# Loading rotary tables whole, and moving one half's output projection and norm into the attention stage

**Profiler page.** One profiled execution on the slowest core, in us unless ns is written; L12 is line 12 of the kernel. 1 busy time (PEld: TensorE's weight loads), 2 busy tenths in 40 slices (PEclk: granted clock), 3 DMA queues, 4 the chain that ended last, 5 costly groups with the idle time before them and its releaser, 6 DMA issues. The chain is left out here.

```text
span 414.2 us, 6768 instructions; the slowest of 8 cores (411.1 to 414.2 us)
## 1 busy us (share of the span) xinstructions
PE 363.4 (88%) x2562; PEld 211.3 (51%) x2562; DVE 260.0 (63%) x460; ACT 250.5 (60%) x479; POOL 76.2 (18%) x96
## 2 busy tenths in 40 slices
PE   7978799999999999999887795789999999958761
PEld 2344233333333333333216654579999999956330
DVE  0698989899999999995000433445433655792336
ACT  1289258888888888889990252544455357712432
POOL 5221100010103024101012113322223241412000
PEclk9999969999999999999995998799999999985865
DMA  6000084100000010000000000000000000000000
GB/s 168 0 0 2 2 245 133 50 28 2 28 4 26 5 28 4 26 5 28 3 28 0 2 0 0 2 0 2 2 1 2 0 2 2 0 0 2 1 0 25
DMA packets 10040, 8.88 MB, mean 21 GB/s; under 512 B 4648, under 2 KB 7368, under 8 KB 9880
## 3 DMA queue, kind: packets, MB, share of 16 engines
q1 hardware_dynamic: 9688, 8.36, 7.1%
q10 hardware_dynamic: 320, 0.10, 0.2%
HBM read 7.95 MB, written 0.32 MB: 20 GB/s over the span
## 5 line engine op out<-in xcount | busy, mean ns | idle before, releaser
L436 DVE TENSOR_REDUCE b_half_max<-b_max_ps 128x2 f32<-128x1024 f32 x128 | 151.1, 1216 | 12.4 <-PE b_max_ps L496 12.2
L377 ACT ACTIVATE b_early<-b_score_ps 128x512 f32<-128x512 f32 x232 | 127.2, 609 | 24.9 <-PE b_score_ps L608 16.5
L496 PE MATMUL b_max_ps<-b_k,b_q 64*128 64x512 f32 x256 | 82.8, 460 | 4.3 <-DVE b_half_max L436 3.4
L608 PE MATMUL b_score_ps<-b_q,b_k 64*128 64x512 f32 x232 | 85.8, 452 | 0.3 <-DMA b_q<-b_shift_t 0.3
L548 PE MATMUL b_out_ps<-b_early,b_v 128*9 128x256 f32 (+1 forms) x888 | 76.8, 418 | 4.7 <-ACT b_early L377 2.7
L608 PEld LDWEIGHTS b_score_ps<-b_q,b_k 64*128 64x128 f32 x232 | 36.0, 188 | 53.2 <-ACT b_early L377 44.6
L496 PEld LDWEIGHTS b_max_ps<-b_k,b_q 64*128 64x128 f32 x256 | 33.9, 187 | 13.6 <-DVE b_half_max L436 8.9
L548 PEld LDWEIGHTS b_out_ps<-b_early,b_v 128*9 128x9 f32 x888 | 13.2, 88 | 46.1 <-ACT b_early L377 20.9
L283 POOL TENSOR_TENSOR held_attended<-b_outs,a_xt 128x512 f32<-128x512 f32 x7 | 8.9, 1277 | 147.1 <-DMA a_xt<-inverse_rows 147.1
L988 ACT ACTIVATE d_qkv<-d_ps 128x256 f32<-128x256 f32 x32 | 11.9, 382 | 29.7 <-DVE d_by_sin L1061 29.7
L1149 DVE SCALAR_TENSOR_TENSOR d_state<-d_state,held_keep,d_ps 128x512 f32<-128x512 f32 x14 | 10.5, 748 | 30.6 <-PE d_ps L1226 29.6
(11 more groups left out here) (180 smaller groups left out, 531.1 us busy)
## 6 DMA issues: line engine op xcount, KB each, us to landing
a_xt<-inverse_rows SPq DMA_DIRECT2D x7, 256.0 KB
b_wqkv<-in_wqkv SPq DMA_DIRECT2D x1, 1536.0 KB, 9.0
a_xt<-in_xT SPq DMA_DIRECT2D x2, 256.0 KB, 4.6
b_q<-b_shift_t SPq DMA_DIRECT2D x32, 4.0 KB
held_w<-in_w SPq DMA_DIRECT2D x2, 256.0 KB, 8.3
held_residual<-in_x SPq DMA_DIRECT2D x1, 512.0 KB, 4.3
a_w<-in_w SPq DMA_DIRECT2D x2, 128.0 KB, 3.8
b_early<-in_cos SPq DMA_DIRECT2D x1, 256.0 KB, 6.1
```

The costliest lines, as they stand in the source:

```text
L377: nc.scalar.activation(probs[:, n % PROBS], scores_of(n), ACT.Exp, scale=float(1.0 / np.sqrt(np.float32(HD)))).then_inc(probs_ready, 1)
L436: nc.vector.tensor_reduce(half_max[:, u % 2, qb, keys, at - 1:at + 1], max_ps[:, bank - 1:bank + 1], AX.X, ALU.max).then_inc(max_read, 1)
L496: nc.tensor.matmul(max_ps[:, m % MAX_BANKS], q[rows_of(hh), pair_of(j, hh), first:first + P], k_[rows_of(hh), pair_of(j, hh), keys * N:(ke ...
L608: nc.tensor.matmul(scores_of(n), k_[rows_of(h), pair_of(j, h), kb * P:(kb + 1) * P], q[rows_of(h), pair_of(j, h), half * N:(half + 1) * N] ...
```

**Starting point.**

| What | Value |
|---|---|
| Time, median of 3 runs | 416.39 us (415.95 to 416.74) |
| The profiled execution: its own time / its span | 415.97 us / 414.2 us |
| Busy share of TensorE / VectorE / ScalarE / GpSimd | 88% / 63% / 60% / 18% |
| Maxima on VectorE (L436), 128 instructions | 151.1 us busy |
| Granted TensorE clock, 200 to 213 us | 1.00 |
| Granted TensorE clock, 213 to 222 us | 0.83 |
| Granted TensorE clock, 222 to 231 us | 0.60 |
| Granted TensorE clock, 231 to 256 us | 1.00 |

**Reference program.**

```python
q = x @ wq.T + bq; k = x @ wk.T + bk; v = x @ wv.T + bv     # 16 heads of 8
q = q * cos + rotate_half(q) * sin                          # same for k
attn = softmax(q @ k.T / sqrt(8))
x = layernorm(x + (attn @ v) @ wo.T + bo)
x = layernorm(x + relu(x @ W1 + b1) @ W2 + b2)              # 128 -> 512 -> 128
```

**Patch.** The tables' first half is loaded whole on the same queue as inputs and weights, with the identity behind it; the spreading matmuls, the copies on ScalarE and the two small loads go. In the attention's last stretch the scores use two of the four banks of the maxima, where they used four; a third bank takes the output projection of the first-worked token half, one chunk of 128 tokens behind the value products of each of four tile groups, and the fourth the transposes of its normed result. VectorE adds the residual and norms beside the last unit, ScalarE takes the root and copies the transposed half. The feed-forward block then starts with that half's hidden matmuls, and projects the other half behind them.

```diff
     ALONE = (UNITS - 1) * STEPS - 8
+    TAIL_BANKS, PROJECT_AT = 2, ALONE + 2 * GH
...
+        wo_ps, turn_ps = max_ps[:, 2], max_ps[:, 3]
...
         # score_bank
-                return (n - ALONE) % (MAX_BANKS + BANKS)
+                return (n - ALONE) % (TAIL_BANKS + BANKS)
...
         # sync
-            sp.dma_start(cos[:, N:2 * N], io["cos0"][:, N:2 * N]).then_inc(cos_loaded, 16)
-            sp.dma_start(sin[:, N:2 * N], io["sin0"][:, N:2 * N]).then_inc(sin_loaded, 16)
+            for k in range(2):
+                sp.dma_start(cos[:, k * N:(k + 1) * N], io["cos0"][:, k * N:(k + 1) * N]).then_inc(cos_loaded[k], 16)
+                sp.dma_start(sin[:, k * N:(k + 1) * N], io["sin0"][:, k * N:(k + 1) * N]).then_inc(sin_loaded[k], 16)
+                if k == 0:
+                    sp.dma_start(identf[:], io["ident"]).then_inc(ident_loaded, 16)
...
         # gpsimd, unit 5
+                    nc.gpsimd.tensor_tensor(xb, held["residual"][:, 1], held["bo"][:].rearrange("p (c d) -> p c d", c=CPT), ALU.add).then_inc(xb_ready, 1)
...
         # scalar
-            act.dma_start(identf[:], io["ident"]).then_inc(ident_loaded, 16)
-            for table, rows in enumerate((io["cos0"], io["sin0"])):
-                act.dma_start(table_rows[table], rows[::HEADS, 0:N]).then_inc(rows_loaded, 16)
...
-            for table in range(2):
-                read_table(table)
...
+            act.wait_ge(eps_set, 1)
+            act.wait_ge(stats_ready, 1)
+            nc.scalar.activation(deviation[:], mean_var[:, :, 1], ACT.Sqrt, bias=eps[:, 0:1]).then_inc(deviation_ready, 1)
             read_out(UNITS - 1)
+            act.wait_ge(x1_turned, 1)
+            nc.scalar.activation(x1t[:, 0], turn_ps, ACT.Copy)
...
         # vector
             invert(UNITS - 2)
+            dve.wait_ge(wo_done, CPT)
+            dve.wait_ge(xb_ready, 1)
+            nc.vector.tensor_tensor(y1, wo_ps.rearrange("p (c d) -> p c d", c=CPT), xb, ALU.add).then_inc(y_ready, 1)
+            dve.wait_ge(y_ready, 1)
+            norm_stats(nc.vector, y1, stats, mean_var, stats_chain, Count(), stats_ready, passed)
+            dve.wait_ge(deviation_ready, 1)
+            norm_apply(nc.vector, y1, lambda c: x1[:, 0, c:c + 1], deviation[:], inverse[:], mean_var, norm_chain, Count(), normed)
...
         # tensor
+            def project_first(c):
+                if c == 0:
+                    pe.wait_ge(consts_loaded, (len(later) + 1) * 16)
+                    pe.wait_ge(attended_ready, GROUPS)
+                for j in range(GROUPS):
+                    done = nc.tensor.matmul(wo_ps[:, c * P:(c + 1) * P], attended[:, j, c * P:(c + 1) * P], held["woT"][:, j],
+                                            start=(j == 0), stop=(j == GROUPS - 1))
+                done.then_inc(wo_done, 1)
+            def turn_first():
+                pe.wait_ge(normed, 1)
+                for c in range(CPT):
+                    done = nc.tensor.transpose(turn_ps[:, c * P:(c + 1) * P], x1[:, 0, c], identf[:])
+                done.then_inc(x1_turned, 1)
...
-            for table in range(2):
-                nc.tensor.matmul(score_ps[:, table], spread[:], table_rows[table], start=True, stop=True).then_inc(tables_spread, 1)
...
                                 apply(*before, 0)
+                                if 0 <= n - PROJECT_AT < CPT * GH:
+                                    project_first((n - PROJECT_AT) // GH)
...
             flip_last_sums()
+            turn_first()
             spread_last_inverses()
...
         # project_out_and_ffn, tensor
-            project(0, 0)
-            project(1, 1)
-            turn(0, 0, 0)
-            step(0, 0, first=True)
-            step(TILES - 1, 1, last=True)
-            turn(1, TILES - 1, 1)
+            spread_out(0)
+            for c in range(CPT):
+                for j in range(GROUPS):
+                    last = nc.tensor.matmul(wo_ps[:, c * P:(c + 1) * P], attended[:, GROUPS + j, c * P:(c + 1) * P], wo[:, j],
+                                            start=(j == 0), stop=(j == GROUPS - 1))
+            last.then_inc(wo_done, 1)
+            gather_in(0)
+            turn(0, 1, 1)
+            pe.wait_ge(x1t_ready, 1)
+            spread_out(1)
+            turn(1, 0, 1)
+            gather_in(1)
+            pe.wait_ge(x2t_ready, 1)
+            turn(1, 1, 2)
```

More of the change, by code:

```diff
@@ L118, in attend @@
         v = sb("b_v", [P, CPB, HEADS, VW])
-        wqkv = sb("b_wqkv", io["wqkv"].shape)
+        wqkv = held["wqkv"]
+        wo_ps, turn_ps = max_ps[:, 2], max_ps[:, 3]
+        xb, y1, x1, x1t = held["xb_first"], held["y1"], held["x1"], held["x1t"]
+        stats, mean_var = sb("b_stats", [P, CPT, 6]), sb("b_mean_var", [P, CPT, 2])
+        deviation, inverse, eps = sb("b_deviation", [P, CPT]), sb("b_inverse", [P, CPT]), sb("b_eps", [P, 1])
         w_high, w_low = held["w_high"], held["w_low"]
@@ L128, in attend @@
         outs, inverses = sb("b_outs", [P, 2, N]), xt
-        spread = sb("a_spread", [HD, P])
-        table_rows = [wqkv[0:HD, table, 0:N] for table in range(2)]
         x_loaded = [sem(f"a_x_loaded{k}") for k in range(2)]
-        cos_loaded, sin_loaded, rows_loaded = sem("a_cos_loaded"), sem("a_sin_loaded"), sem("a_rows_loaded")
-        spread_ready, tables_spread, tables_ready = sem("a_spread_ready"), sem("a_tables_spread"), sem("a_tables_ready")
+        cos_loaded, sin_loaded = [sem(f"a_cos_loaded{k}") for k in range(2)], [sem(f"a_sin_loaded{k}") for k in range(2)]
         weights_loaded = [sem(f"a_weights_loaded{z}") for z in range(2)]
@@ L156, in attend @@
         attended_ready = sem("b_attended_ready")
+        eps_set, xb_ready, wo_done, y_ready, passed = sem("b_eps_set"), sem("b_xb_ready"), sem("b_wo_done"), sem("b_y_ready"), sem("b_passed")
+        stats_chain, norm_chain, stats_ready = sem("b_stats_chain"), sem("b_norm_chain"), sem("b_stats_ready")
+        deviation_ready, normed, x1_turned = sem("b_deviation_ready"), sem("b_normed"), sem("b_x1_turned")
         block = ctx.enter_context(nc.Block())
@@ L168, in tile_at @@
             return u, i // GH // 2, i // GH % 2, i % GH
-        later = [name for name in held if name in io and name != "ident"]
+        later = [name for name in held if name in io and name not in ("ident", "wqkv")]
         def rows_of(h):
@@ L212, in scores_of @@
                 return score_ps[:, bank]
-            return max_ps[:, bank] if bank < MAX_BANKS else score_ps[:, bank - MAX_BANKS]
+            return max_ps[:, bank] if bank < TAIL_BANKS else score_ps[:, bank - TAIL_BANKS]
         @block.sync
@@ L292, in _ @@
             nc.gpsimd.memset(v[:], 1.0).then_inc(ones_set, 1)
+            nc.gpsimd.memset(eps[:], EPS).then_inc(eps_set, 1)
             for i in range(len(SIDES)):
@@ L305, in _ @@
                     nc.gpsimd.tensor_tensor(w_low[:], wqkv[:], w_high[:].bitcast(F32), ALU.subtract).then_inc(w_split, 1)
+                if u == 5:
+                    pool.wait_ge(w_split, 2)
+                    pool.wait_ge(consts_loaded, (len(later) + 1) * 16)
+                    nc.gpsimd.tensor_tensor(xb, held["residual"][:, 1], held["bo"][:].rearrange("p (c d) -> p c d", c=CPT), ALU.add).then_inc(xb_ready, 1)
         @block.scalar
         def _(act):
-            act.dma_start(identf[:], io["ident"]).then_inc(ident_loaded, 16)
-            for table, rows in enumerate((io["cos0"], io["sin0"])):
-                act.dma_start(table_rows[table], rows[::HEADS, 0:N]).then_inc(rows_loaded, 16)
             act.dma_start(bias[:], io["bias0"]).then_inc(bias_loaded, 16)
@@ L316, in take_high @@
                 nc.scalar.activation(high[:, i], turned[:, i], ACT.Copy).then_inc(high_ready, 1)
-            def read_table(table):
-                act.wait_ge(tables_spread, table + 1)
-                nc.scalar.activation((cos, sin)[table][:, 0:N], score_ps[:, table], ACT.Copy).then_inc(tables_ready, 1)
             def read_placed(t, side):
@@ L388, in _ @@
             dve.wait_ge(ident_loaded, 16)
-            nc.vector.tensor_copy(spread[:].rearrange("k (d g) -> k d g", g=HEADS),
-                                  identf[0:HD, 0:HD].unsqueeze(2).broadcast_to([HD, HD, HEADS])).then_inc(spread_ready, 1)
             by_side = identf[:].rearrange("p (g s r) -> p s g r", g=2, s=2)
@@ L398, in _ @@
                 dve.wait_ge(projected, i + 1)
[L399 to L402, removed]
+                dve.wait_ge(cos_loaded[k], 16)
                 nc.vector.scalar_tensor_tensor(out=cos_part[:, i % 2], in0=plain, scalar=bias[:, 2 * z:2 * z + 1],
                                                in1=cos[:, at], op0=ALU.add, op1=ALU.mult)
-                if k:
-                    dve.wait_ge(sin_loaded, 16)
+                dve.wait_ge(sin_loaded[k], 16)
                 nc.vector.scalar_tensor_tensor(out=sin_part[:, i % 2], in0=other, scalar=bias[:, 2 * z + 1:2 * z + 2],
@@ L501, in score_bank_free @@
                 if what == "score" and n >= ALONE:
```

(144 more changed lines are left out.)

**Outcome.** Change in run time: -1.2%.

The changed kernel takes 411.12 us (median of three executions, 409.64 to 412.72) where the kernel before takes 416.25 us: the ratio is 0.9877, 95% interval 0.9829 to 0.9924, so 5.1 us less.

What follows compares the result with a forecast made beforehand. VectorE's maxima were taken to bound the 180 us after the start, then ScalarE's exponentials from 196 us. Head -3.7, attention's tail +3.4 and feed-forward block -5.6 sum to -5.9 us: 410.5 us, range 407.5 to 413.5.

Steps and rivals of the forecast that it cites:

- the head: Kernel's opening: without the spreading matmuls VectorE's first rotation starts near 10 us instead of 14.18, carried through the maxima, about -3.7 us.
- the attention's tail: From 196 us: projection quarters between exponential groups +2.4 us, table load and root +0.4, turn about 0.6; sum +3.4 us.
- the feed-forward block: First projection, norm and turn (12.9 us) leave its front, hidden matmuls inherit the slow clock; 35.2 to about 29.6 us, -5.6.
- The step that put 0.7 us on each of four groups: Attention's tail: 0.96 us of projection per group against 0.25 us idle, about 0.7 us late each, less a first buffer, +2.4.
- The table load with the root: Behind the last exponential: Sqrt's table load (1.28 us) and root precede the output read, which had 1.24 us of wait; +0.4 us.
- the turn of the normed half: Attention's end: turning the normed half ahead of the inverses' spread adds about 0.6 us.
- The way to slower: 512 KB more of tables delay identity and first rotation to 14 us, tail groups pay full 0.96 us: 418 us; slower 0.09.

**Why the prediction was right, and where it was off.**

The forecast was 410.5 us, 5.9 us less, from three terms: -3.7 for the head, +3.4 for the attention's tail, -5.6 for the feed-forward block. The changed kernel took 411.12 us, 5.1 us less (ratio 0.9877, 0.9829 to 0.9924), with the signs of all three as forecast. The sum came nearer than its terms: the head's gain was put 1.7 us too high and the block's 1.5 too low, and that these two cancel is luck. **The main cause of the gain is that the feed-forward block no longer begins with the first half's projection, norm and turn: it takes 28.0 us instead of 35.1, 7.1 us less on the mean core, of which the attention's tail gives 2.9 back; the earlier start of the maxima adds 2.0.** With the head changed alone the kernel took 2.0 us less than before (ratio 0.9952, 0.9933 to 0.9971), with tail and block changed alone also 2.0 us less (0.9952, 0.9921 to 0.9982); on the mean core they are 2.2 and 4.7 us.

- **The head, "about -3.7 us": mis-sized.** The forecast let the first rotation start near 10 us, and it started at 10.40 on average. But it was set against 14.18 us, read from the slowest core alone, which was also the latest of all eight; their mean was 12.80. (From 14.18 to 10 is 4.2; the -3.7 stands for a start at 10.5.) So the rotation came 2.4 us earlier and the maxima ended 2.0 us earlier. The identity, now behind the first tables in the queue, landed at 9.0 to 11.3 us (the forecast had estimated 9.5, with no row for it) and was the last thing the rotation waited for; with the identity loaded first again the rotation started at 8.91 us, and the last maximum ended another 1.5 us earlier.
- **The tail, +3.4 us: right in kind, +2.9 measured.** The step that put 0.7 us on each of four groups came out: ScalarE waits 0.66 us for scores at three of them and 0.20 at the first, and the last maximum to the last exponential takes 27.52 us instead of 24.91 on every core, +2.6. With only the banks of the scores cut from seven to five, and no projection moved, it stayed 24.9, so the cost comes with the projection's time on TensorE and not from the missing banks alone. The table load with the root and the turn of the normed half were put at 1.0 us together, and that was too much: the stretch behind the last exponential grew by 0.25 on the mean core, and by 0.33 where the clock was full before and after (5.15 to 5.48). Of that the load (1.28 us) and the root make 0.28, since 1.24 us of wait had stood there already; the turn, put at 0.6, costs under 0.1, since TensorE does it while VectorE takes the reciprocals that TensorE's next step waits for. The Trainium skill ("ScalarE: Activation LUTs", section "What ACT_TABLE_LOAD costs") adds a drain of about 1.38 us to such a load; in this trace the root started 1.30 us behind the load's start, with the last exponential ending 0.02 us ahead of it, so no drain is seen.
- **The block, -5.6 us: too small, -7.1.** The forecast gave the hidden matmuls the lower clock, 6.3 us, and the block 29.6. That is what the slowest core shows: 5.99 us and 29.2. But on three cores, the fastest among them, they ran at the full clock, 3.67 us, and the block took 26.8 to 26.9. Before, the clock fell at the attention's end on all eight cores; now on six, and for 3 to 10 us instead of 7 to 10. Why it stayed up on the other two is not shown.
- **The sum on the slowest core: a step that was missing.** The terms were added as if every core moved alike. Over all executions compared the mean core fell by 6.4 us and the slowest by 5.0; in the profiled execution, the longest of the three, by 6.9 and 3.3. The loss comes with the tail and the block: with the head changed alone the cores lay 5.3 us apart on average, as before (5.4); with tail and block changed alone 8.9, and the mean core fell by 4.7 us, the slowest by 2.3. In the profiled execution the granted clock goes with most of it. The slowest core, core 0, ended 4.6 us behind the mean core; 0.4 of that stood there at the last maximum, and 4.2 came behind the last exponential. Between 216 and 232 us it had a mean clock of 0.68, and the fastest, core 2, had 1.00. The part behind the feed-forward block took 157.1 to 157.6 us on the four cores that had the clock at its lower level for 10 to 14 us around the retention layer's start, and 153.4 to 154.4 on the four that had it so for 3 to 7. With TensorE's waits filled by idle matmuls the attention's end and the block took the same on all four cores compared (5.48 and 26.4 us), these ended at 400.4 to 405.7 us, and the one execution that counts took 407.69 us. That shows the clock as the cause at the attention's end. At the retention layer it fell even so on two of the four, and what decides it there stays open.
- **The way to slower did not come.** It wanted the rotation held back to 14 us and the full 0.96 us on each group; the rotation was never later than 11.6 us, and the groups paid 0.77 (2.73 instead of 1.96 us apart).

**What to carry to other kernels.**

Read a landmark from every core before pricing a change to it: the row of the slowest core may be an extreme, and here it overstated the head's gain by more than a microsecond. Work moved from a serial front into a stage that another engine paces is paid at the rate at which it exceeds the slack there (0.96 us of matmuls into 0.25 us of wait cost about 0.7), and it pays if the front that it leaves was longer. Where the time is that of the slowest of several cores, a change that lets only some of them keep the clock is worth less than its mean (4.7 us on the mean core and 2.3 on the slowest, with tail and block changed alone), and how far the cores lie apart is read from more than one execution; and when a load joins a queue, ask what it now stands ahead of.

**What the runs showed of the hardware that was not expected.**

The same program, in the same execution, had the full clock on one core and half of it, for most of the way, on another at the same place: the hidden matmuls took 3.67 us on core 2 and 5.99 on core 0, behind the same 1.08 us of wait. The Trainium skill ("TensorE: Matmul & The Clock Gate", "Part 1: The HAM clock gate") says that the gate has only two levels and that where a change falls differs from run to run; the trace of the changed kernel agrees, with the retention layer's matmuls starting every 0.43 us or every 0.23 us and nothing steady between, and shows that it also differs from core to core. Filling a 4 us wait with 3.6 us of matmuls did not always keep the clock: on two cores it stayed up through the layer's start, and on two others it fell, on one of them about a microsecond into the work behind the wait.
